# A recommender tower: pair products and xd on GpSimd, three of ten groups and a one-instruction sum on VectorE

### Which function is being tuned?

```python
e = jnp.stack([tbl_0[ids[:, 0]], ..., tbl_38[ids[:, 38]]], axis=1)   # 1024 x 39 x 16
# two CIN layers are summed into z; F0 = 39, D = 16
x0 = xk = e
for idx, s in enumerate([128, 128, 128]):
    out = einsum('bid,bjd,ijs->bsd', x0, xk, w[idx]) + b[idx][None, :, None]
    outs.append(out); xk = out
z = sum(concatenate(outs[1:], axis=1), axis=-1)
h = relu(concatenate([z, dense_ctx], axis=1) @ W_top1 + b_top1)
h = relu(h @ W_top2 + b_top2)
y = h @ W_top3
```

### Which lines change?

VectorE scales groups 1, 4 and 7 (12 fields a block) where it scaled 4 and 9 (8 fields); ScalarE the other seven (27 fields, before 31). Five additions a block over 32 leaves become one `tensor_reduce` over 28 leaves, which reads leaf by leaf for each column. The products of field pairs (from quad 1 on) and xd move from VectorE to GpSimd, where they stand between the lookups. The seven layer-0 tiles of a quad stand at every fifth slot from 1 to 31 (before: 14 to 28), the grams at 3, 8, 13, 18 (before: 2, 5, 8, 12), the turn of x at 5 (before: 10), layer 2 at 20 to 39, two fields a slot. At the start GpSimd does three sets of lookups ahead of the products of quad 1.

```diff
-FIELDS = [range(4 * n, 4 * n + 4) for n in range(8)] + [range(32, 35), range(35, 39)]
-DVE_GROUPS = (4, 9)
-ACT_GROUPS = (0, 1, 2, 3, 5, 6, 7, 8)
+FIELDS = [range(4 * n, min(4 * n + 4, F)) for n in range(GROUPS)]
+DVE_GROUPS = (1, 4, 7)
+ACT_GROUPS = (0, 2, 3, 5, 6, 8, 9)
-LEAVES = 32
-ONTO = {4: 2, 9: 7}
+ONTO = {1: 0, 4: 3, 7: 6}
+LEAF = {i: k for k, i in enumerate(i for n in ACT_GROUPS for i in FIELDS[n])}
+LEAVES = len(LEAF) + 1
-L0_AT = {14: 0, 16: 1, 18: 2, 20: 3, 22: 4, 24: 5, 28: 6}
-GRAM_AT = {2: 0, 5: 1, 8: 2, 12: 3}
-TURN_X_AT = 10
-LAYER2_AT = {15 + 2 * n: range(3 * n, 3 * n + 3) for n in range(F // 3)}
+L0_AT = {1 + 5 * n: n for n in range(TILES)}
+GRAM_AT = {3: 0, 8: 1, 13: 2, 18: 3}
+TURN_X_AT = 5
+LAYER2_AT = {20 + n: range(2 * n, min(2 * n + 2, F)) for n in range(20)}
...
# GpSimd
+            def quad(q, par, before, first=False, ahead=2, looks=True):
+                if ahead > 0:
+                    product(q + 1, 1 - par, 5)
+                    product(q + 1, 1 - par, 6)
+                if looks:
+                    stage(q + 3, 1 - par, before)
+                for n in range(LOOKUPS):
+                    if looks:
+                        lookup(1 - par, idx_now[:, 1 - par, :], n)
+                    if n % 2 == 0 and n < 10:
+                        if n == 8:
+                            diagonal(q, par, first)
+                        if ahead > 1:
+                            product(q + 2, par, n // 2)
...
+            for n in range(LOOKUPS):
+                lookup(0, idx[:, 0:LOOKUPS], n)
+            for n in range(LOOKUPS):
+                lookup(1, idx[:, LOOKUPS:2 * LOOKUPS], n)
+            pool.wait_ge(consts_in, 16 * 6)
+            pool.wait_ge(x_one, 1)
+            stage(2, 0, 1)
+            for n in range(LOOKUPS):
+                lookup(0, idx_now[:, 0, :], n)
+            for tile in range(5):
+                product(1, 1, tile)
+            quad(0, 0, 1, first=True)
...
# VectorE
+            def reduce(q, c, first=False):
+                b = q * QBLOCKS + c
+                dve.wait_ge(act_scaled, scaled(9, b))
+                dve.wait_ge(dve_scaled, scaled(7, b))
                 if not first:
+                    dve.wait_ge(g_made, (q - 1) * QBLOCKS + c + 1)
+                nc.vector.tensor_reduce(y[:, c, :], m[:, c % 2, :, :].rearrange("p i s -> p s i"), mybir.AxisListType.X,
+                                        ALU.add).then_inc(summed, 1)
...
                 for c in range(QBLOCKS):
                     before = (q, c - 1) if c else (q - 1, QBLOCKS - 1)
+                    scale(q, par, c, 1)
+                    if c > 0 or n > 0:
+                        reduce(*before, n == 0 or (n == 1 and c == 0))
+                    scale(q, par, c, 4)
+                    scale(q, par, c, 7)
+                    if c == 3 and not last:
                         split_v(q + 1, 1 - par)
```

More of the change, by code:

```diff
@@ L39, with scaled @@
 GROUPS = 10
-FIELDS = [range(4 * n, 4 * n + 4) for n in range(8)] + [range(32, 35), range(35, 39)]
-DVE_GROUPS = (4, 9)
-ACT_GROUPS = (0, 1, 2, 3, 5, 6, 7, 8)
+FIELDS = [range(4 * n, min(4 * n + 4, F)) for n in range(GROUPS)]
+DVE_GROUPS = (1, 4, 7)
+ACT_GROUPS = (0, 2, 3, 5, 6, 8, 9)
 BANKS = 5
-RING = BANKS - 1
 NA, ND = len(ACT_GROUPS), len(DVE_GROUPS)
+ACT0 = sum(n >= BANKS for n in ACT_GROUPS)
+DVE0 = sum(n >= BANKS for n in DVE_GROUPS)
 SLOTS = QBLOCKS * GROUPS
-LEAVES = 32
-STEPS = 5
-ONTO = {4: 2, 9: 7}
+ONTO = {1: 0, 4: 3, 7: 6}
+LEAF = {i: k for k, i in enumerate(i for n in ACT_GROUPS for i in FIELDS[n])}
+LEAVES = len(LEAF) + 1
 STORED = 16 * PARTS
-L0_AT = {14: 0, 16: 1, 18: 2, 20: 3, 22: 4, 24: 5, 28: 6}
-GRAM_AT = {2: 0, 5: 1, 8: 2, 12: 3}
-TURN_X_AT = 10
-LAYER2_AT = {15 + 2 * n: range(3 * n, 3 * n + 3) for n in range(F // 3)}
-def leaf(i):
-    return i if i < 16 else i - 4
+L0_AT = {1 + 5 * n: n for n in range(TILES)}
+GRAM_AT = {3: 0, 8: 1, 13: 2, 18: 3}
+TURN_X_AT = 5
+LAYER2_AT = {20 + n: range(2 * n, min(2 * n + 2, F)) for n in range(20)}
+def scaled(group, b):
+    if group in DVE_GROUPS:
+        return b * ND + (DVE_GROUPS.index(group) + 1 + DVE0)
+    return b * NA + (ACT_GROUPS.index(group) + 1 + ACT0)
 def bass_dlrm_cin_tower(nc, t):
@@ L146, in bass_dlrm_cin_tower @@
         pairs_in = [sem(f"pairs_in{i}") for i in range(TILES)]
+        first_pairs_ready = sem("first_pairs_ready")
         pairs_ready = sem("pairs_ready")
@@ L226, in quad @@
                 load_x(q + 2)
-                sp.wait_ge(pairs_ready, (q + 1) * TILES + 1)
+                sp.wait_ge(pairs_ready, q * TILES + 1)
                 load_fields(q + 2, par)
@@ L240, in _ @@
             load_x(1)
-            sp.wait_ge(pairs_ready, 1)
+            sp.wait_ge(first_pairs_ready, 1)
             load_fields(1, 1)
@@ L264, in _ @@
         def _(pool):
-            pool.wait_ge(idx_ready, 1)
[L267 to L286, removed]
+            def lookup(par, rows, n):
+                nc.gpsimd.indirect_dma_start(
+                    out=looked[:, par, n, :], out_offset=None, in_=t["tables"],
+                    in_offset=bass.IndirectOffsetOnAxis(ap=rows[:, n:n + 1], axis=0),
+                ).then_inc(looked_up[par], 16)
@@ new lines, in product, with diagonal @@
+            def product(q, par, tile):
+                pool.wait_ge(fields_in, (q + 1) * 16)
+                pool.wait_ge(pairs_in[tile], (q + 1) * 16)
+                nc.gpsimd.tensor_tensor(pairs[0:ROWS, tile, :], pairs[0:ROWS, tile, :], fields[:, par, :],
+                                        ALU.mult).then_inc(pairs_ready, 1)
+            def diagonal(q, par, first=False):
+                pool.wait_ge(x_ready, q + 1)
+                if not first:
+                    pool.wait_ge(g_made, q * QBLOCKS)
+                rows = QBLOCKS * FX
+                nc.gpsimd.tensor_tensor(
+                    xd[:].rearrange("p c i b -> p (c i) b"),
+                    x[:, par, :, :].rearrange("p c i -> p (c i)").unsqueeze(2).to_broadcast([P, rows, BLOCK_SAMPLES]),
+                    mask[:].unsqueeze(1).to_broadcast([P, rows, BLOCK_SAMPLES]), ALU.mult).then_inc(xd_ready, 1)
@@ new lines, in stage @@
+            def stage(q, par, before):
+                pool.wait_ge(looked_up[par], before * (16 * LOOKUPS))
+                nc.gpsimd.tensor_copy(idx_now[:, par, :], idx[:, bass.ds(q * LOOKUPS, LOOKUPS)]).then_inc(idx_staged, 1)
+                pool.wait_ge(xt_stored, (q - 1) * STORED)
+                pool.wait_ge(idx_staged, q - 1)
+                pool.sem_inc(lookups_begun, 1)
+            def quad(q, par, before, first=False, ahead=2, looks=True):
[12 more added lines that the diff above has]
+                            product(q + 2, par, n // 2)
@@ L288, in _ @@
+            with pool.Fori(0, (QUADS - 4) // 2) as j:
+                quad(2 * j + 1, 1, j + 2)
+                quad(2 * j + 2, 0, j + 2)
+            quad(QUADS - 3, 1, 0, looks=False)
+            quad(QUADS - 2, 0, 0, ahead=1, looks=False)
+            quad(QUADS - 1, 1, 0, ahead=0, looks=False)
         @block.tensor
@@ L300, in layer0 @@
                     pe.wait_ge(vl_ready, q)
-                pe.wait_ge(pairs_ready, q * TILES + tile + 1)
+                if first:
+                    pe.wait_ge(first_pairs_ready, tile + 1)
+                else:
+                    pe.wait_ge(pairs_ready, (q - 1) * TILES + tile + 1)
                 pe.matmul(pv[:, :], w0[:, tile, :], pairs[0:ROWS, tile, :], start=(tile == 0),
@@ L310, in post @@
                     pe.wait_ge(vl_ready, q + 1)
[L311 to L314, removed]
+                last = (n + BANKS) % GROUPS
+                free = dve_scaled if last in DVE_GROUPS else act_scaled
+                pe.wait_ge(free, scaled(last, b if last < n else b - 1))
                 pts = slice(c * P, (c + 1) * P)
@@ L322, in gram @@
             def gram(q, c, first=False):
-                pe.wait_ge(summed, (q * QBLOCKS + c + 3) * STEPS)
+                pe.wait_ge(summed, q * QBLOCKS + c + 3)
                 pe.wait_ge(xd_ready, q + 1)
@@ L371, in quad @@
                         layer2(q, LAYER2_AT[at], q + 2)
-            pe.sem_inc(act_scaled, RING)
-            pe.sem_inc(dve_scaled, 1)
+            pe.sem_inc(act_scaled, ACT0)
+            pe.sem_inc(dve_scaled, DVE0)
             pe.wait_ge(consts_in, 16 * 6)
@@ L396, in _ @@
             pe.wait_ge(mlp_in, 7 * 16)
-            pe.wait_ge(act_scaled, QUADS * QBLOCKS * NA + RING)
+            pe.wait_ge(act_scaled, scaled(9, QUADS * QBLOCKS - 1))
+            pe.wait_ge(dve_scaled, scaled(7, QUADS * QBLOCKS - 1))
             pe.wait_ge(z_kept, SEGMENTS - 1)
@@ L460, in scale @@
                     act.wait_ge(x_ready, q + 1)
-                    act.wait_ge(summed, (b + 1) * STEPS)
+                    act.wait_ge(summed, b + 1)
                 act.wait_ge(t_ready, b * GROUPS + n + 1)
                 for k, i in enumerate(FIELDS[n]):
```

(41 more changed lines are left out.)

### Where does the old version spend its time?

How to read it: one execution, slowest core, us unless ns; L and a number is a source line. 1 busy time by engine, 2 the same in 40 slices (tenths; PEclk the granted TensorE clock), 3 DMA queues, 4 the chain that set the end, 5 groups by cost and what they waited for, 6 DMA issues and landing times.

```text
span 1406.5 us, 22673 instructions
## 1 busy us (share of the span) xinstructions
PE 1296.5 (92%) x5072; PEld 929.0 (66%) x5072; DVE 1099.8 (78%) x1957; ACT 1146.9 (82%) x4186; POOL 472.5 (34%) x386
## 2 busy tenths in 40 slices
PE   1899999999999999999999999999999999999898
PEld 0566666766676666666686666666677666666653
DVE  3588988888768888888858888898867898888810
ACT  1699888988778988889858889999868999898912
POOL 7775433333432333444421444443313440000000
PEclk9999999999999999999999999999999999999999
DMA  5632222222112222222112222212221211211000
GB/s 172 160 81 53 57 56 63 64 64 64 41 28 62 64 64 63 53 56 52 49 47 63 55 56 53 53 50 57 61 63 38 52 51 55 59 57 33 1 1 0
DMA packets 60217, 79.86 MB, mean 57 GB/s; under 512 B 12859, under 2 KB 25936, under 8 KB 60156
## 3 DMA queue, kind: packets, MB, share of 16 engines
q1 hardware_dynamic: 46504, 72.91, 18.0%
q0 software_dynamic: 11264, 2.70, 2.4%
q10 hardware_dynamic: 2388, 3.60, 0.8%
HBM read 74.00 MB, written 5.12 MB: 56 GB/s over the span
## 4 chain that ended last, share of the span: by engine, by line
PE 59%; ACT 23%; DVE 8%; issue 7%; POOL 1%; DMA 1%; ACTq 0%; SPq 0%; DVEq 0%
ACT m L464 21%; PE pv L302 12%; PE pt L318 11%; PE pt L320 11%; PE pt L319 11%; PE px L339 5%; PE pg L328 5%; DVE m L593 5%; DVE m L574 3%; ACT g L471 1%; PE px L294 1%; PE pt L415 1%; POOL looked L270 1%; PE pt L351 1%; PE pt L353 1%
## 5 line engine op out<-in xcount | busy, mean ns | idle before, releaser
L464 ACT ACTIVATE m<-pt,x 128x128 f32<-128x128 f32 x3968 | 1085.6, 477 | 163.5 <-PE pt L320 154.4
L318 PE MATMUL pt<-w1h,vh 128*128 128x512 f32 (+1 forms) x1280 | 631.0, 493 | 34.0 <-DVE m L574 32.1
L270 POOL DMA_INDIRECT looked<-tables_dram,idx_now x330 | 432.3, 1310 | 674.3 <-DMA xt_dram<-looked 579.5
L593 DVE TENSOR_TENSOR m<-m 128x2048 f32<-128x2048 f32 (+3 forms) x512 | 591.7, 1156 | 13.2
L320 PE MATMUL pt<-w1h,vl 128*128 128x512 f32 (+1 forms) x1280 | 499.6, 390 | 0.0
L319 PE MATMUL pt<-w1l,vh 128*128 128x512 f32 (+1 forms) x1280 | 499.0, 390 | 0.0
L574 DVE SCALAR_TENSOR_TENSOR m<-pt,x,m 128x128 f32<-128x128 f32 x1024 | 287.5, 344 | 182.5 <-PE pt L320 180.7
L318 PEld LDWEIGHTS pt<-w1h,vh 128*128 128x128 f32 x1280 | 241.0, 188 | 151.7 <-issue 56.7
L319 PEld LDWEIGHTS pt<-w1l,vh 128*128 128x128 f32 x1280 | 242.2, 189 | 99.7 <-issue 52.2
L320 PEld LDWEIGHTS pt<-w1h,vl 128*128 128x128 f32 x1280 | 240.9, 188 | 51.6
L302 PE MATMUL pv<-pairs,w 117*128 117x512 f32 x448 | 231.1, 599 | 4.7 <-DVE pairs L557 4.7
(11 more groups left out here) (38 smaller groups left out, 169.6 us busy)
## 6 DMA issues: line engine op xcount, KB each, us to landing
pairs<-xt_dram SPq DMA_DIRECT2D x224, 234.0 KB
fields<-xt_dram SPq DMA_DIRECT2D x32, 234.0 KB
looked<-tables_dram,idx_now POOLq DMA_INDIRECT x330
xt_dram<-looked SPq DMA_DIRECT2D x64, 53.6 KB
xrow<-xt_dram SPq DMA_DIRECT2D x32, 78.0 KB
xt_dram<-looked SPq DMA_DIRECT2D x32, 48.8 KB
pairs<-wt_dram SPq DMA_DIRECT2D x2, 512.0 KB, 4.8
w<-w_dram ACTq DMA_DIRECT2D x1, 409.5 KB
```

The costliest lines, as they stand in the source:

```text
L270: nc.gpsimd.indirect_dma_start(out=looked[:, par, n, :], out_offset=None, in_=t["tables"], in_offset=bass.IndirectOffsetOnAxis(ap=rows[:, ...
L318: pe.matmul(out, vh[:, par, pts], w1h[:, cols], start=True, stop=False)
L464: ins = nc.scalar.activation(m[:, c % 2, leaf(i), :], pt[:, n % BANKS, k * S:(k + 1) * S], ACT.Copy, scale=x[:, par, c, i:i + 1])
L593: nc.vector.tensor_tensor(out, a, e, ALU.add).then_inc(summed, 1)
```

### What were the times without the change?

| what | before |
|---|---|
| time, median of 3 runs | 1405.59 us (1404.19 to 1406.07) |
| the profiled execution: time / span | 1408.65 us / 1406.5 us |
| TensorE matmul busy | 1296.5 us (92%) |
| ScalarE busy | 1146.9 us (82%) |
| VectorE busy | 1099.8 us (78%) |
| GpSimd busy | 472.5 us (34%) |
| first and last `post` group start | 41.8 us and 1333.4 us |
| VectorE product of pairs (x224) / xd (x32), mean of one | 685 ns / 1485 ns |
| GpSimd lookup (x330 in the loop), mean of one | 1310 ns, 0.30 us between two |
| chain of waits, shares | PE 59%, ACT 23%, DVE 8%, issue 7% |

### What was expected?

The prediction took TensorE to bound the loop: 32 x 36 plus 50 us of layer 2, 1202 us, plus 30 us of hand-over waits; 42 + 1239 + 72, minus a few, gave 1350 us, 8 in 10 between 1322 and 1395.

### What happened to the run time?

Change in run time: +23.2%.

The kernel after the change takes 1732.23 us (median of 4, 1728.91 to 1734.06) against 1405.76 us before: the ratio is 1.232, 95% interval 1.230 to 1.234, so it is 326 us slower. The profiled execution's span is 1732.2 us.

The account below looks back on a forecast made before the run.

Parts of the forecast that it names:

- the price of the sum: VectorE's one sum over 28 leaves, 3584 elements, at 1.12 ns an element: 4.0 us against 4.9 us.
- The way to slower that the prediction named: Sum with 512-byte inner step at half speed, 8 us a block: VectorE 46 us a quad, kernel about 1590 us; slower 0.13.
- The second step: Main loop: TensorE becomes the limit at 36 us a quad, with ScalarE at 33 us and VectorE at 30 us.
- The 30 us left for such hand-overs: Main loop: 30 us of hand-over waits left on top of the 1202 us TensorE floor.
- The start: Quad 1's products stand behind the third lookups, ending at 54 us: about 7 us lost, partly hidden by waits already there.
- ScalarE's scaling: Main loop: 16 fields a quad taken from ScalarE, whose work falls from 37 to 33 us a quad.
- the 2.5 times allowed for: GpSimd takes work that cost VectorE 6.3 us; even at 2.5 times that, with 19 us of lookups, it stays at 35 us.

### Why was the prediction wrong?

The main cause is the one-instruction sum on VectorE. It reads the 28 leaves of a column 512 bytes apart and takes 6.47 us a block; made to read as many neighbouring values, with all else as it is, it takes 3.875 us and the kernel 1452.5 us in place of 1732.2 us. So 280 of the 326 us lost hang on that distance.

**The step that failed: the price of the sum.** The prediction took 1.12 ns an element from the old additions and came to 4.0 us. That rate is the longest addition's, 2.292 us for 2048 elements; the row that the prediction points to has four lengths together, 1.20 ns an element:

```profile
L593 DVE TENSOR_TENSOR m<-m 128x2048 f32<-128x2048 f32 x128 | 293.4, 2292 | 5.5
```

Those additions read along a row; no row of the kernel before showed a read with a step of 512 bytes. At neighbouring values the one-instruction sum takes 1.08 ns an element and 3.9 us, so the count and the rate were right; the distance adds another 0.72 ns to each element, a factor of 1.67. The Trainium skill, page "Advanced Engine Details and Errata", section "SBUF Cachelines", says that SBUF is read in lines of 16 bytes and that an access that goes to another line each time pays a penalty; by that rule the trace agrees, 1.81 against 1.08 ns. The way to slower that the prediction named was this one, with 8 us and a chance within the 0.13 for slower: its cause was right, the chance far too small for a read that no row covered, and its 1590 us too low, for the step that follows.

**The second step: what bounds the kernel then.** The prediction compared sums of work: TensorE 36 us a quad, VectorE 30, ScalarE 33. By that view a sum of 6.47 us would bring VectorE to about 40 us, and the kernel to hardly more than before. Measured is a quad of 49.5 us with VectorE busy 73% and ScalarE 60%. What sets it is a ring: the sum stands between VectorE's scalings of groups 1 and 4, TensorE can't make group 9 until group 4 has left its bank (a ring of five), and VectorE can't scale group 1 of the next block until TensorE has made groups 9, 0 and 1 and ScalarE has scaled group 0. One block goes 1.0 + 6.4 + 1.1 + 3.8 = 12.3 us around it. Cutting the sum in two halves around the scaling of group 4, with as much work for VectorE, took 122 us off (1610.1 us), which shows that the place counts. The 30 us left for such hand-overs was mis-sized for a sum of this length: waiting for VectorE's scaling cost TensorE 229 us of stops, before the change 32, and the same matmuls kept it busy 1422 us in place of 1296, since behind such stops its clock was granted at 0.50, the 1.2 GHz level (800.0 to 802.5 us; mean of the whole 0.916, before 0.996). The prediction had no term for the clock.

**The sum as predicted would not have given 1350 us either.** With 3.875 us for the sum the kernel takes 1452.5 us, 3.4% above before; with 2.0 us (half of the values) 1421.1 us. With half of the values TensorE no longer waits for scaled banks, and two other waits stand: 55 us, at the end of a quad, for vl, the low part of layer 0's result, which every group of the next quad needs; and 11 us at the start. The change has VectorE split vl off behind its last scaling of a quad, where before the split stood ahead of the last block's scalings and TensorE waited 1.8 us for it in all. That the last tile of layer 0 now stands at slot 31 in place of 28 doesn't show in this wait: VectorE waited for the high part, which ScalarE makes of the tiles' result and the split needs, only once, 4.2 us. Without both waits, 1354 us would be left by subtraction; that was not tried, and neither was a split further ahead, nor the old slots alone.

**The start.** The prediction took 7 us for quad 1's products standing behind the third set of lookups. TensorE stops 12.4 us for them: it is ready for them at 42.6 us, and the first comes at 54.9 us. Before the change TensorE had one stop of 2.5 us between 42 and 62 us, so there was little to hide it behind.

**What was right.** ScalarE's scaling fell by 127 us. GpSimd can carry its new work: a product takes 1.29 us, 1.88 times VectorE's 0.685 us, and xd 2.41 against 1.485 us, within the 2.5 times allowed for; cut to almost nothing, with the strided sum kept, the kernel stays at 1736.6 us. The Trainium skill, page "GPSIMD Engine Reference", section "3.1 Elementwise — side-by-side cycle accounting", gives 1.96 times for a tensor_tensor addition of 2048 elements; the product's 1.88 comes near it, xd's 1.62 is lower.

**What hides behind the cause.** Going back to additions is no remedy while GpSimd multiplies: five additions in place of the sum took 5.96 us and the kernel 1712.6 us; with GpSimd's multiplications cut down as well, 4.40 us and 1482.1 us. The one-input sum does not suffer so (6.45 us with GpSimd's multiplications cut down, 6.47 us with all of them). The Trainium skill, page "GPSIMD Engine Reference", section "1. Specifications", says that GpSimd shares its SBUF interfaces with VectorE and that VectorE's instructions with two SBUF inputs contend; by that rule the trace agrees.

### What carries over to other kernels?

Price an instruction by its shape and by the distance between the values that it reads next to each other: fewer instructions over the same elements can take longer, and a price from another access pattern is none. Before sums of busy time are compared, follow a buffer that is handed around: what stands between taking it and freeing it, on an engine that works in order, adds to the period (here 280 us over 128 blocks, 2.2 us a block, for 2.6 us of sum), and cutting the long instruction in two around the freeing took 122 us off. Where work is to move to GpSimd, look at what VectorE runs beside it: VectorE's two-input additions were held up by GpSimd's multiplications here, its one-input sum was not.

### What did the runs show of the hardware that was not expected?

A sum over 28 values at 512 bytes from each other took 1.81 ns an element, over neighbours 1.08 ns, with the same count of results. An addition of 128 x 128 that takes 0.29 us alone lasted 4.18 us beside 3.6 us of GpSimd's multiplications: it went on until just after they had both ended. GpSimd's lookups were longer beside additions as well: they took 1.31 us on average beside VectorE's additions before the change, 1.01 us after it beside the one-input sum, and 1.29 us when the additions were put back (1.28 us with GpSimd's multiplications cut down too).
